# Graph network kernel: indices ahead of weights in the opening, and a semaphore of its own for the attribute copy

**Profile.** The page is one execution under the profiler, slowest core; times in us unless marked ns, Lnnn a source line. Parts: engine busy times, 40 slices in busy tenths (PEclk is TensorE's granted clock), DMA queues, the critical chain, the costliest instruction groups (busy, mean ns, idle before and its releaser), DMA issues.

```text
span 2735.4 us, 38837 instructions
## 1 busy us (share of the span) xinstructions
PE 1919.9 (70%) x11017; PEld 1468.3 (54%) x11017; DVE 1723.7 (63%) x3383; ACT 1059.0 (39%) x2227; POOL 1602.1 (59%) x1641
## 2 busy tenths in 40 slices
PE   1788888888887777677677666766766756556554
PEld 1566665655665555556556556666666633333332
DVE  4455545545455787787787788888888843333333
ACT  0344444444444444444444444444444311111111
POOL 4777777777776555555555423333333347777776
PEclk9899999999998999999999998888888657777777
DMA  3344333333322333333333333333333322222221
GB/s 98 59 66 67 71 73 69 73 66 70 74 66 70 94 101 94 94 101 95 93 101 97 92 91 97 90 98 101 101 100 93 94 69 72 76 68 77 76 70 51
DMA packets 300280, 226.26 MB, mean 83 GB/s; under 512 B 79958, under 2 KB 258041, under 8 KB 300153
## 3 DMA queue, kind: packets, MB, share of 16 engines
q1 hardware_dynamic: 249036, 187.54, 26.0%
q0 software_dynamic: 51200, 38.27, 7.8%
HBM read 155.73 MB, written 74.66 MB: 84 GB/s over the span
## 4 chain that ended last, share of the span: by engine, by line
POOL 33%; PE 27%; issue 19%; DVE 11%; ACT 7%; SPq 1%; DMA 1%; POOLq 0%; DVEq 0%; ACTq 0%
PE bank L715 15%; POOL e_rows L607 14%; POOL slot_table L611 7%; POOL out_dram L611 7%; POOL e_src L607 5%; PE bank L706 3%; ACT d_hid L856 3%; DVE d_x L1018 3%; PE bank L727 2%; DVE d_u L1027 2%; PE bank L780 2%; PE bank L728 2%; PE bank L805 1%; ACT d_sq L837 1%; DVE e_var L1012 1%
## 5 line engine op out<-in xcount | busy, mean ns | idle before, releaser
L607 POOL DMA_INDIRECT e_src<-edge_rows,source_all x600 | 592.6, 988 | 585.3 <-PE bank L780 326.6
L607 POOL DMA_INDIRECT e_rows<-in_x_dram,index_all x400 | 393.3, 983 | 154.7 <-issue 121.6
L837 ACT ACTIVATE d_sq<-d_u 125x512 f32<-125x512 f32 x400 | 246.7, 628 | 507.3 <-DVE d_u L1027 366.5
L607 POOL DMA_INDIRECT slot_wide<-slot_table,index_all x200 | 200.8, 1004 | 255.1 <-DVE source_all L1173 198.3
L1027 DVE TENSOR_TENSOR d_u<-bank,bias 125x512 f32<-125x512 f32 x300 | 201.4, 684 | 204.6 <-PE bank L715 202.0
L780 PE MATMUL bank<-ident,e_src 125*64 125x125 f32 (+1 forms) x600 | 131.7, 372 | 269.0 <-DMA e_src<-edge_rows,source_all 168.7
L1018 DVE TENSOR_TENSOR d_x<-d_u,d_inv 125x512 f32<-125x512 f32 x400 | 276.6, 692 | 13.7
L1012 DVE TENSOR_REDUCE d_var<-d_sq 125x8 f32<-125x512 f32 x400 | 256.5, 675 | 6.4 <-DMA out_dram<-d_x 4.8
L715 PE MATMUL bank<-w_out_a,d_hid 128*125 128x128 f32 x800 | 162.9, 285 | 119.4 <-ACT d_hid L856 119.4
L1094 DVE TENSOR_TENSOR_SCAN e_agg<-e_mask,e_agg,bank 64x500 f32<-64x500 f32 (+1 forms) x150 | 187.0, 1247 | 90.4 <-PE bank L824 68.1
L780 PEld LDWEIGHTS bank<-ident,e_src 125*64 125x64 f32 (+1 forms) x600 | 86.3, 164 | 293.5 <-issue 287.9
(11 more groups left out here) (191 smaller groups left out, 4526.8 us busy)
## 6 DMA issues: line engine op xcount, KB each, us to landing
e_mask<-same_row SPq DMA_DIRECT2D x150, 250.0 KB
edge_rows<-e_new SPq DMA_DIRECT2D x150, 224.0 KB
e_rows<-edge_rows SPq DMA_DIRECT2D x150, 224.0 KB
d_rows<-in_x_dram SPq DMA_DIRECT2D x100, 224.0 KB
out_dram<-d_x SPq DMA_DIRECT2D x100, 224.0 KB
e_mask<-forget_row SPq DMA_DIRECT2D x50, 250.0 KB
e_src<-edge_rows,source_all POOLq DMA_INDIRECT x600
e_rows<-in_x_dram,index_all POOLq DMA_INDIRECT x400
```

The source lines that it names most:

```text
L607: pool.indirect_dma_start(out=o, out_offset=None, in_=table, in_offset=bass.IndirectOffsetOnAxis(ap=idx_col, axis=0)).then_inc(s, 16)
L837: act.activation(o_sq, u, ACT.Square).then_inc(squared, 1)
```

**Old kernel.**

| What | Value |
|---|---|
| median of three runs | 2739.64 us |
| the profiled execution | 2737.12 us, span 2735.4 us |
| busy: TensorE / VectorE / GpSimd / ScalarE | 70% / 63% / 59% / 39% of the span |
| chain that ended last | GpSimd 33%, TensorE 27%, issue 19%, VectorE 11% |
| layer 0's gathers on GpSimd (e_rows, L607) | 400 of 983 ns; idle before them 33.1 us once for L984, else issue, at most 0.3 us each |
| layer 0's scatters on GpSimd (slot_table, L611) | 200 of 1039 ns; idle before them issue alone, at most 0.3 us each |
| idle of TensorE before the transposes of e_rows (L706) | 142.8 us, of which 123.7 us for the gathers |
| SyncE's nine requests for indices and the slot table (L381 to L415) | 22.94 to 26.31 us |

**Computes.**

```python
def _layernorm(x, eps=1e-05):
    return (x - mean(x)) / sqrt(var(x) + eps)

# layer 0: message network on (x[src], x[dst], edge_attr), summed by dst, then an update network
# layer 1: segment_sum(x[src], dst) @ W.T + b
# layer 2: mean and deviation over each node and its neighbours, gamma, beta
# layer 3: segment_max(relu([x_i, x_j - x_i] @ W_edge + b_edge), dst) + x @ W_res + b_res
x = _layernorm(x + layer0(x, src, dst, edge_attr_32, ...))
x = _layernorm(x + layer1(x, src, dst, W, b))
x = _layernorm(x + layer2(x, src, dst, gamma, beta))
x = _layernorm(x + layer3(x, edge_index, W_edge, b_edge, W_res, b_res))
```

**Patch.** SyncE requests the indices and clears the slot table ahead of the weights, right after `in_order`. The attributes' copy counts on `attr_copied` instead of `copied`; GpSimd waits for the two index copies alone, and SyncE waits for the attributes' copy before the first loads of the main part. VectorE casts the indices and copies the index columns before the weights; the masks (`same_f`, `forget_f`) have a semaphore of their own, `k_masks`, and come after the index columns. TensorE transposes the indices before the weight W1.

```diff
@@ sync
-            sp.dma_start(attr_sorted..., edge_attr...).then_inc(copied, 16)
+            sp.dma_start(attr_sorted..., edge_attr...).then_inc(attr_copied, 16)
+            sp.wait_ge(in_order, 1)
+            dst_o, src_o = dst_sorted[:, 0], src_sorted[:, 0]
+            load_dst(dst_o, ld_i)
+            sp.dma_start(src_i[:, :, :], halves(src_o, 0)).then_inc(ld_i, 16)
+            ...
+            sp.dma_start(slot_table.rearrange("(p k) o -> p (k o)", p=P), minus_one[:, :]).then_inc(slots_clear, 16)
             sp.wait_ge(k_zero, 2)
             ...
                 sp.dma_start(o, i).then_inc(ld_w if n < N_WORKED else ld_p, 16)
-            sp.wait_ge(in_order, 1)
-            dst_o, src_o = dst_sorted[:, 0], src_sorted[:, 0]
-            load_dst(dst_o, ld_i)
-            ...
-            sp.dma_start(slot_table.rearrange("(p k) o -> p (k o)", p=P), minus_one[:, :]).then_inc(slots_clear, 16)
-            sp.wait_ge(k_flags, 1)
+            sp.wait_ge(k_masks, 1)
             sp.dma_start(halves(same_row[0, :], 0), same_f[:, :, :]).then_inc(flags_out, 16)
             sp.dma_start(halves(forget_row[0, :], 0), forget_f[:, :, :]).then_inc(flags_out, 16)
             sp.wait_ge(flags_out, 32)
+            sp.wait_ge(attr_copied, 16)
@@ gpsimd
-            pool.wait_ge(copied, 48)
+            pool.wait_ge(copied, 32)
             falling = pool.value_load(disorder_i[0:1, 0:1])
             with pool.If(falling > 0):
+                pool.wait_ge(attr_copied, 16)
+                pool.nop(nofuse=True)
@@ tensor
             pe.wait_ge(k_ident, 2)
-            pe.wait_ge(ld_w, 16 * N_WORKED)
-            pe.transpose(bank[3][0:D, 0:D], w_raw[0:D, 1, :], ident[0:D, 0:D]).then_inc(k_tr, 1)
             pe.wait_ge(k_flags, 1)
             ...
             last.then_inc(k_tr, 1)
+            pe.wait_ge(ld_w, 16 * N_WORKED)
+            pe.transpose(bank[3][0:D, 0:D], w_raw[0:D, 1, :], ident[0:D, 0:D]).then_inc(k_tr, 1)
@@ vector
             dve.wait_ge(k_ident, 2)
+            dve.wait_ge(ld_i, 16 * 8)
+            for o, i in ((dst_f, dst_i), (src_f, src_i), (near_f, next_i)):
+                link(dve.tensor_copy(o[:, :, :], i[:, :, :]))
+            link(dve.tensor_tensor(near_f[:, :, :], near_f[:, :, :], dst_f[:, :, :], ALU.is_equal))
+            dve.scalar_tensor_tensor(last_f[:, :, :], near_f[:, :, :], FAR, dst_f[:, :, :], ALU.mult, ALU.add).then_inc(k_flags, 1)
+            link(dve.tensor_copy(same_f[:, :, :], prev_i[:, :, :]))
+            link(dve.tensor_copy(edge2[:, :], edge2_i[:, :]))
+            dve.wait_ge(k_tr, 1)
+            for k in range(3):
+                link(dve.tensor_copy(index_cols[:, k, :], bank[k][0:P, 0:NT]))
+            dve.engine_nop().then_inc(k_idx, 1)
+            link(dve.tensor_scalar(fill_row[:, :], edge2[:, :], 2.0, None, ALU.add))
+            link(dve.tensor_tensor(same_f[:, :, :], same_f[:, :, :], dst_f[:, :, :], ALU.is_equal))
+            dve.tensor_scalar(forget_f[:, :, :], same_f[:, :, :], -LOW, LOW, ALU.mult, ALU.add).then_inc(k_masks, 1)
             dve.wait_ge(ld_w, 16 * N_WORKED)
             ...
-            dve.wait_ge(k_tr, 1)
+            dve.wait_ge(k_tr, 2)
             center(w_l1[0:D, 0:D], bank[3][0:D, 0:D], 0, D)
             ...
-            dve.wait_ge(ld_i, 16 * 8)
-            ...
             place_f = near_f
```

More of the change, by code:

```diff
@@ L207, in build_gnn @@
         copied = sem("copied")
+        attr_copied = sem("attr_copied")
+        k_masks = sem("k_masks")
         falls = sem("falls")
@@ L388, in _ @@
                 sp.dma_start(o[:, 0].rearrange("(k m) -> k m", k=8), i.rearrange("(k m) -> k m", k=8)).then_inc(copied, 16)
-            sp.dma_start(attr_sorted.rearrange("(k m) d -> k (m d)", k=200), edge_attr.rearrange("(k m) d -> k (m d)", k=200)).then_inc(copied, 16)
+            sp.dma_start(attr_sorted.rearrange("(k m) d -> k (m d)", k=200), edge_attr.rearrange("(k m) d -> k (m d)", k=200)).then_inc(attr_copied, 16)
+            sp.wait_ge(in_order, 1)
+            dst_o, src_o = dst_sorted[:, 0], src_sorted[:, 0]
+            load_dst(dst_o, ld_i)
+            sp.dma_start(src_i[:, :, :], halves(src_o, 0)).then_inc(ld_i, 16)
+            sp.dma_start(next_i[:, 0, :], dst_o[1:HALF * P + 1].rearrange("(t p) -> t p", p=P)).then_inc(ld_i, 16)
+            sp.dma_start(next_i[0:HALF - 1, 1, :], dst_o[HALF * P + 1:E - P + 1].rearrange("(t p) -> t p", p=P)).then_inc(ld_i, 16)
+            sp.dma_start(next_i[HALF - 1:HALF, 1, 0:P - 1], dst_o[E - P + 1:E].rearrange("(a p) -> a p", a=1)).then_inc(ld_i, 16)
+            sp.dma_start(slot_table.rearrange("(p k) o -> p (k o)", p=P), minus_one[:, :]).then_inc(slots_clear, 16)
             sp.wait_ge(k_zero, 2)
```

**Estimate beforehand.** The prediction took GpSimd's indirect transfers in the first layer as the bound. Of 20 us of earlier gathers, about 10 us would survive the wait for TensorE: 2739.6 - 10 = 2729.6 us; it predicted 2729.5 us, range 2721 to 2737 us.

**After the run.** Run time stayed within half a per cent, down by 0.36%.

| | before | after |
|---|---|---|
| median | 2739.49 us (6 runs) | 2728.77 us (6 runs, 2726.1 to 2732.05) |
| ratio | 1 | 0.9964, 95% interval 0.9951 to 0.9977 |
| the profiled execution | 2737.12 us, span 2735.4 us | 2727.2 us, span 2725.5 us |

A forecast was written before the change was run, and what follows sets the result against it.

The forecast's parts named there:

- GpSimd bounds the layer: First layer: GpSimd issues 600 indirect transfers back to back, with 0.3 us issue gaps; moving its first gathers moves the layer.
- The first gather at about 24 us: Opening, GpSimd: index requests leave at 12.5 us, so the first gather starts at about 24 us, 20 us earlier.
- VectorE starts on the weights at 27 to 29 us: Opening: weights requested from about 16 us, used 11 to 13.2 us later; after VectorE's work TensorE starts near 52.5 us.
- the second step must wait for TensorE until about 64.5 us: First layer: GpSimd's second step, due at 55 us, waits for TensorE's first transposes, leaving about 10 us of gain.
- TensorE keeps up afterwards: First layer after the second step: TensorE waits for gathers there, so it should keep up; about 10 us remain.
- The strongest way to the other side: Opening: attribute copy delays index loads, weights land 12 us later, TensorE starts near 65 us; 2742 us; chance of slower 0.05.

**Why the prediction was right.**

The cause: GpSimd's indirect transfers set the pace of the first layer, they started 20.0 us earlier (23.67 us against 43.69), and 11.38 us of that were lost again in a wait for TensorE, whose start hardly moved (53.25 us against 53.46). GpSimd fills two buffers, one for each half of a step, and can begin its second step only when TensorE has transposed what lies in the first. It began it 9.2 us earlier than before (65.39 us against 74.63), and that is the lead that the kernel has at its end, 9.9 us between the two spans. The prediction of 2729.5 us met 2728.77 us. That it met it within 0.7 us is partly luck: the interval of the ratio is some 3.6 us to either side, and the same kernel, measured again in another series, saved 7.3 us and not 10.7.

- That GpSimd bounds the layer: right. After the change it waits in the layer once for the index columns (13.1 us), once for TensorE (11.4 us), and otherwise for issue gaps of 0.3 us. That whatever moves its first gather moves the layer holds only as far as the wait for TensorE lets it: of 20.0 us of start 9.2 were left.
- The first gather at about 24 us, because the index requests leave once the order of the edges is known, estimated at 12.5 us: the requests left at 12.44 us and the gather started at 23.67.
- That VectorE starts on the weights at 27 to 29 us, because their requests now stand behind the indices: it did at 28.40 us, 12.75 us after the first request (11 to 13.2 us were assumed; no row shows the 11). Its weight work and degree part took 14.6 and 10.3 us, about as before (14.4 and 10.1), and TensorE's first block came at 53.25 us, where 52.5 was estimated.
- That the second step must wait for TensorE until about 64.5 us: it began at 65.39 us, after a wait of 11.38 us. Two runs show that this wait is the link. With eight idle gathers put ahead, the useful gathers started 10.7 us later, the wait fell to 2.5 us and the second step began only 1.8 us later; the kernel took 2733.78 us, 0.9967 of its time before, where the change alone takes 0.9964. With VectorE's and TensorE's work on the degrees left out, TensorE started at 42.99 us, the wait fell to 2.2 us, the second step began at 56.68 us, and the kernel took 2726.61 us, 0.995 of its time before.
- That TensorE keeps up afterwards, and that the lead lasts: right for the change, with a lead of 9.0 to 10.2 us at every stage. With TensorE's own start moved it looks less than one to one: without the degree part the kernel was 4.7 us faster than the changed one in the same series, although the second step led by 7.1 us. Layer 1 took 3.5 us more there, because VectorE started one instruction 0.16 us later in 23 places of the layer. So constant a delay points to the program without the degree part rather than to TensorE's start; no run parts the two, and its cause isn't known.
- The strongest way to the other side, that the attributes' copy delays the index loads and the weights: it did not happen by 12 us. The copy landed near 17 us, but neither the indices nor the weights wait for it any more, and VectorE had the indices at 18.50 us. With the copy counted on the common semaphore again a part of it happens: index requests 5.3 us later, TensorE 6.2 us later, and a saving of 4.7 us (2736.77 us) in place of 10.7. The prediction gave this semaphore no term of its own; it carries about half of the gain.

No one part does it alone: with the requests in the new order and VectorE and TensorE as before the kernel took 2746.72 us, 5.2 us more than the 2741.49 us before in the same series.

One rule that could have turned the result was that VectorE's weight work, which now runs under the gathers, holds them up. The eight gathers that started in that stretch (28.40 to 42.98 us) took 0.94 to 1.00 us each, and 0.98 us was the mean of all before:

```profile
28.85 0.94 POOL L612 DMA_INDIRECT e_rows<-in_x_dram,index_all  x1 [0.30 <-issue]
29.13 0.20 DVE L968 COPY w_out_b<-w_out_a 128x64 f32<-128x64 f32 x1
...
30.10 0.94 POOL L612 DMA_INDIRECT e_rows<-in_x_dram,index_all  x1 [0.30 <-issue]
```

The Trainium skill, "SBUF — State Buffer", section "SBUF: two separate sides", describes such a lock: a VectorE copy in a two-port mode keeps GpSimd from writing the descriptors of its transfers. In this stretch the trace shows nothing of it; a copy of 0.20 us inside a gather left the gather at 0.94 us. Whether the copy ran in such a mode the trace doesn't show.

**What to carry to other kernels.**

When an engine's start is moved forward, look for the next thing that it waits for and when that is ready: with two buffers the lead is capped by the consumer's first release, here at 9 of 20 us. A semaphore that counts several transfers is as late as the slowest; and what stands behind its wait in a request queue, here the weights, can cost more than what waits for it openly. Moving the requests without the work that uses them made the kernel slower, so the order on the queue and the order on the engines belong together.

**What the runs showed of the hardware that was not expected.**

VectorE's first cast of 100x250 elements takes 4.87 us while GpSimd's memsets run (5.05 us before the change), and 0.29 us later, in the same shape. It ends 0.2 us after the last memset does; timeline of the changed kernel:

```profile
4.67 4.87 DVE L938 CAST dst_f<-dst_i 100x250 f32<-100x250 int32 x1 [4.67 <-DMA prev_i<-in_dst_dram]
...
9.17 0.19 POOL L542 MEMSET ident<- 128x128 f32 x1
```

The Trainium skill, "SBUF — State Buffer", section "Who interferes with whom", says that a cast can claim the port pair that VectorE shares with GpSimd, and that whoever issues first has it for the whole instruction. The trace fits a lock, but the cast was held over a row of thirteen memsets of 0.2 to 0.5 us each, not over one instruction, and no run moved the memsets to show that they are the cause. The order check that follows the cast gates the index requests. Not all of the 4.6 us (4.87 less 0.29) can be won there by a shorter cast alone: GpSimd, which gives the signal `in_order`, works until 10.55 us itself, 1.9 us before the first index request at 12.44. None of this was tried.

TensorE's first products of 128x128 took 0.38 us a pair in the profile of the kernel before and in both of the changed kernel, and 0.63 us for the first half of them or more in the other five. Its first transposes of the edges came 10.6 to 10.8 us after its first block in the three and 12.2 to 12.9 us after it in the five. The profile's granted clock doesn't tell them apart: it read 1.00, the full clock, over these products with 0.38 us (60 to 65 us in the changed kernel) and with 0.63 us (65 to 70 us with the engines' order put back).
